# Chunked state-space scan: the sum of skip and state terms moves from TensorE to VectorE

## The chip, the cores and the metric

One core of one Trainium2 chip runs the whole program. The metric is device time in microseconds: the median of the runs of a kernel. For the kernel before it is 1407.31 us (three runs, 1407.27 to 1408.05).

## The reference, cut to what matters

The program is four layers on x, a 1 x 2048 x 256 tensor, each with a layer norm before and after it and a residual: local and global attention, a mixture of experts, a Mamba2 layer (in_proj, a short convolution, a chunked scan, out_proj), and an MLP with 4-bit weights. The change lies in the scan:

```
x_in  = x / dt[..., None]
y_ssm = ssd_chunk_scan(x_in * dt[..., None], -dt, Bm, Cm, CHUNK)   # CHUNK = 128
#   Y_diag = einsum('bcshn,bczhn,bhcsz,bczhp->bcshp', Cm, Bm, Lm, X)      within a chunk
#   Y_off  = einsum('bcshn,bchpn,bhcs->bcshp', Cm, states, exp(A_cum))    from the state before the chunk
Du    = D[None, None, :, None] * x_in
yf    = (y_ssm + Du).reshape(b, L, D_INNER)
out   = einsum('bld,ed->ble', yf * silu(z + z_bias), out_proj_w)
```

There are 64 heads of 8 channels (512 in all), 8 groups of heads that share B and C of 64 states, and 16 chunks of 128 positions. For every chunk yf = Y_diag + Y_off + Du.

## The kernel before, in words

Each layer is one or more blocks in which every engine runs its own instruction stream, written out by hand; semaphores order them, and each engine takes its instructions in order. The scan is the function `scan`. All its loops are unrolled: 16 chunks c, and in each chunk 8 steps s, one for every group of 8 heads, with n = 8c + s. Arrays are transposed: channels on partitions, positions along the free axis, so the 512 channels are four tiles of 128 x 128 for a chunk. The names below are those of the profile.

In step s of chunk c the engines do this:

- TensorE (PE): `difference(n + 2)` (L2269) writes the exponents of the step after next to one of two PSUM buffers (sc_D); it first waits until ScalarE has taken step n's out of it. Then comes one half of `within`, which sums one tile m of yf in PSUM (sc_Yd): in odd steps half 0, in even steps half 1. A call of `within` covers two steps of masks (a pair). Half 0 starts the sum: two products with the identity (L2314) bring in the skip term (tile m of xc) and the state term (tile 4 + m of xc); both halves add sixteen small products with the masks of two steps (L2320; a 32-bit product appears as two rows of a matmul and two of a weight load). After that comes the step's side work for the next chunk: `gathered` in step 0 (L2292), `turn_b` in step 1 (L2251), `turn_x` in step 2 (L2258), `from_state` in steps 3 and 4 (L2300, to sc_Yo), `products` of C and B in steps 5 and 6 (L2281, to sc_W).
- ScalarE (ACT): the exponential of step n (L2234), 128 x 1024, into one of six mask buffers (four in y, two in sc_exm); after step 2's `state_out` (L2222, the new state for `from_state`), after step 3's `turned_b`, after step 4's `turned_x` (L2203), and after step 7's `products_out` (L2213), two copies of C·B that the next chunk's masks need. `state_out` stands ahead of the exponential of step 3, `turned_x` ahead of that of step 5, and `products_out` ahead of the next chunk's first exponential.
- VectorE (DVE): the mask of step n (L2170, `scalar_tensor_tensor`), when its exponential is there. After step 0's it multiplies sc_Yo by the gain and writes the state term to xc (L2176); after step 1's `state(c)`, two operations on the state (L2137, L2145), of which the second waits for the first; after step 2's `combine(c - 1)` (L2152, sc_Yd of the chunk before times the gate); after step 3's `decayed(c + 1)` (L2127); after step 5's `skipped(c + 1)` (L2159), which multiplies xc by the skip factor in place.
- GpSimd (POOL) masks the two copies of C·B; the SP queue loads the exponents' inputs, the gain and the skip factors of the next chunk. The gain of a chunk is loaded when L2176 of the chunk before is done (`yo_used`), its skip factors when L2159 is (`dx_ready`).

The tail (`tail`, the output projection and the MLP) is a block of its own and starts when all engines have left the scan; its first load is that of out_proj's weights (L2445).

Of the kernel before, what the change touches and what calls it, by code (L numbers as in the profile page):

```python
# [11 lines left out]
ALU = mybir.AluOpType  # L12
# [1530 lines left out]
XT = DI // P  # L1543
# [486 lines left out]
def scan(nc, g, xc, z, decT, diff):  # L2030
# [3 lines left out]
    with ExitStack() as ctx:  # L2034
        sem = lambda n: nc.alloc_semaphore(f"sc_{n}")
# [22 lines left out]
        Yo, Yd = pb("Yo", [P, XT, P]), pb("Yd", [P, XT, P])  # L2058
# [2 lines left out]
             "own", "zeroed", "tb_done", "t_done", "xm_ready", "xd_ready", "bt_ready", "cb_done", "cb_copied", "cbm_ready",  # L2061
             "st_done", "s_scaled", "st_used", "sn_ready", "yo_done", "yo_used", "diff_done", "exp_done", "m_ready",
             "yd_done", "comb", "dx_ready")]
        gain_in, skip_in = sem("gain_in"), sem("skip_in")
        last_in = sem("last_in")
        NG8 = NC * SG

        def cols(c):
            return slice(c * P, (c + 1) * P)

        with nc.Block() as block:

            @block.sync
            def _(sp):
                def load_rep(a, dst, c, done):
                    src = g.rep_dram[a, :, c, :, :].rearrange("h i n -> h (i n)")
                    sp.dma_start(dst.rearrange("p i n -> p (i n)"),
                                 src.unsqueeze(1).to_broadcast([VH // XT, VP, XT * P])).then_inc(done, 16)

                for k in range(2):  # L2080
                    src = g.last_dram.rearrange("(i k j) c -> k i (j c)", k=2, j=GV)[k, :, :]
                    sp.dma_start(last[k * SN:(k + 1) * SN, :, :, :].rearrange("p i j c -> p i (j c)"),
                                 src.unsqueeze(0).to_broadcast([SN, XT, GV * NC])).then_inc(last_in, 16)
                load_rep(0, gain, 0, gain_in)
                load_rep(1, skip, 0, skip_in)
                for c in range(NC):
                    for m in range(4):
                        pair = 4 * c + m
                        if pair + DR // 2 < NG8 // 2:
                            sp.wait_ge(diff_done, 2 * pair + 2)  # L2090
                            diff.load_dm(sp, g, pair + DR // 2)
                        if m == 1 and c + 1 < NC:
                            sp.wait_ge(yo_used, c + 1)
                            load_rep(0, gain, c + 1, gain_in)
                        if m == 2 and c + 1 < NC:
                            sp.wait_ge(dx_ready, c + 1)
                            load_rep(1, skip, c + 1, skip_in)
                        if m == 3 and c + 2 < NC:
                            sp.wait_ge(diff_done, 2 * pair + 2)
                            diff.load_dl(sp, g, c + 2)  # L2100
# [16 lines left out]
            @block.vector  # L2117
            def _(dve):
                for op in (Sc[:, :, :], Sn[:, :, :]):
                    dve.memset(op, 0.0).then_inc(zeroed, 1)  # L2120
                dve.wait_ge(zeroed, 2)

                def decayed(c):
                    dve.wait_ge(t_done, c + 1)
                    if c:
                        dve.wait_ge(st_done, c)
                    dve.tensor_tensor(Xd[:, :].rearrange("p (h v) -> p h v", v=VP),  # L2127
                                      W[0][:, :].rearrange("p (h v) -> p h v", v=VP),
                                      decT[:, c, :].unsqueeze(2).to_broadcast([P, VH, VP]), ALU.mult
                                      ).then_inc(xd_ready, 1)  # L2130

                def state(c):
                    if c == 0:
                        dve.wait_ge(last_in, 32)
                    else:
                        dve.wait_ge(st_used, c)
                    dve.tensor_tensor(Ss[:, :, :].rearrange("p i (j v) -> p (i j) v", v=VP),  # L2137
                                      Sc[:, :, :].rearrange("p i (j v) -> p (i j) v", v=VP),
                                      last[:, :, :, c:c + 1].rearrange("p i j a -> p (i j) a")
                                      .to_broadcast([P, XT * GV, VP]), ALU.mult).then_inc(s_scaled, 1)  # L2140
                    dve.wait_ge(s_scaled, c + 1)
                    dve.wait_ge(st_done, c + 1)
                    if c:
                        dve.wait_ge(sn_ready, 2 * c)
                    dve.tensor_tensor(Sc[:, :, :], Ss[:, :, :],  # L2145
                                      W[0][:, 0:XT * SN].rearrange("p (i n) -> p i n", n=SN),
                                      ALU.add).then_inc(st_used, 1)

                def combine(c):
                    dve.wait_ge(yo_used, c + 1)  # L2150
                    dve.wait_ge(yd_done, 4 * c + 4)
                    dve.tensor_tensor(z[:, :, cols(c)], z[:, :, cols(c)], Yd[:, :, :], ALU.mult).then_inc(comb, 1)  # L2152

                def skipped(c):

                    x = xc[:, 0:XT, cols(c)]
                    dve.wait_ge(t_done, c + 1)
                    dve.wait_ge(skip_in, 16 * (c + 1))
                    dve.tensor_tensor(x, x, skip, ALU.mult).then_inc(dx_ready, 1)  # L2159

                decayed(0)
                skipped(0)
                for c in range(NC):
                    u = c % 2
                    for s in range(SG):
                        n = c * SG + s
                        if s < 2:
                            dve.wait_ge(cbm_ready, 2 * c + s + 1)
                        dve.wait_ge(exp_done, n + 1)
                        dve.scalar_tensor_tensor(out=EX[n % ER], in0=EX[n % ER], scalar=1.0,  # L2170
                                                 in1=CBm[:, u, s % 2, s // 2, :].unsqueeze(1).to_broadcast([P, GV, P]),
                                                 op0=ALU.min, op1=ALU.mult).then_inc(m_ready, 1)
                        if s == 0:
                            dve.wait_ge(yo_done, c + 1)
                            dve.wait_ge(gain_in, 16 * (c + 1))
                            dve.tensor_tensor(xc[:, XT:2 * XT, cols(c)], gain, Yo[:, :, :],  # L2176
                                              ALU.mult).then_inc(yo_used, 1)
                        if s == 1 and c + 1 < NC:
                            state(c)
                        if s == 2 and c:  # L2180
                            combine(c - 1)
                        if s == 3 and c + 1 < NC:
                            decayed(c + 1)
                        if s == 5 and c + 1 < NC:
                            skipped(c + 1)
                combine(NC - 1)
# [59 lines left out]
            def _(pe):  # L2246
# [57 lines left out]
                def within(pair, half):  # L2304
                    c, m = divmod(pair, 4)
                    if half == 0:
                        pe.wait_ge(m_ready, 2 * pair + 2)
                        if m == 0:
                            if c:
                                pe.wait_ge(comb, c)  # L2310
                            pe.wait_ge(dx_ready, c + 1)
                            pe.wait_ge(yo_used, c + 1)
                        for part in (m, XT + m):
                            pe.matmul(Yd[:, m, :], g.ident[:, :], xc[:, part, cols(c)], start=(part == m), stop=False,  # L2314
                                      skip_group_check=True)
                    for j in range(2 * half, 2 * half + 2):
                        for q in range(4):
                            n = 2 * pair + q // 2
                            w0 = (4 * m + q) * QW + WINDOW[j]
                            mm = pe.matmul(Yd[32 * q:32 * q + 32, m, :], Xm[:, c % 2, w0:w0 + 32],  # L2320
                                           EX[n % ER][:, 4 * (q % 2) + j, :], start=False, stop=(j == 3),
                                           skip_group_check=True)
                    if half:
                        mm.then_inc(yd_done, 1)
# [577 lines left out]
```

## Time and profile before

| | |
|---|---|
| median of 3 runs | 1407.31 us |
| the profiled execution, its own time | 1404.0 us |
| its span, first to last instruction | 1402.2 us |
| busy share of the span, PE / DVE / ACT / POOL | 86% / 54% / 43% / 15% |
| the scan's stretch | about 767 to 1027.4 us |

The span is the time between the first and the last instruction in the profile; 1.8 us of the execution lie around it. A row of the timeline gives the start, the length, the engine, the line of the kernel, the operation, what is written from what and how many instructions stand together; in brackets the idle time of the engine just before it and what ended it. Starts and lengths are in us from the span's start.

### The profile page before, as it was taken

The page shows a single profiled execution, that of the slowest core. Times are in us where ns is not written, and L with a number is a line of the kernel's source. Part 1 is how long each engine was busy: PE and PEld are TensorE (multiplying, and loading weights), DVE is VectorE, ACT ScalarE, POOL GpSimd, SP SyncE. Part 2 cuts the span into 40 slices and gives each one's busy share as a digit, 9 for nine tenths or more (in the row PEclk, how much of TensorE's full clock was granted, in tenths as well). Part 3 has the DMA queues.
Part 4 walks back from the last instruction along what each step waited for, and adds up shares of the span by engine and source line. Part 5 has one row for each costly group of instructions (what it writes and reads, how often), then busy time and mean ns, then how long its engine had stood idle before and what let it go on. Part 6 is the DMA issues. An engine that isn't in the chain of part 4 may idle for free. (4 is left out here: it accounts for less than half of the span.)

```text
span 1402.2 us, 23572 instructions
## 1 busy us (share of the span) xinstructions
PE 1210.2 (86%) x8855; PEld 757.8 (54%) x8904; DVE 751.2 (54%) x1455; ACT 598.8 (43%) x984; POOL 210.6 (15%) x356
## 2 busy tenths in 40 slices
PE   6958889735999999278895899999989999999998
PEld 5835556423656666123342566666665455565557
DVE  5759867417321111359698678887767911111114
ACT  2436678323211222164786666776733311111112
POOL 5621372250440000312000010000000000000000
PEclk9979999776999999678997999999999999999999
DMA  4765445419310111320300111111151100000001
GB/s 141 201 184 125 105 109 116 96 36 382 137 61 27 45 45 42 127 71 10 57 0 15 45 38 38 45 45 39 36 160 50 47 0 0 0 1 1 0 0 60
DMA packets 91670, 95.99 MB, mean 68 GB/s; under 512 B 28158, under 2 KB 73246, under 8 KB 91566
## 3 DMA queue, kind: packets, MB, share of 16 engines
q1 hardware_dynamic: 88494, 90.21, 22.7%
q0 software_dynamic: 3072, 4.36, 1.2%
q8 instruction: 70, 1.15, 0.4%
q14 instruction: 34, 0.28, 0.1%
HBM read 64.86 MB, written 24.83 MB: 64 GB/s over the span
## 5 line engine op out<-in xcount | busy, mean ns | idle before, releaser
L2699 ACT ACTIVATE tl_gelu<-tl_G 128x512 f32<-128x512 f32 x64 | 38.2, 597 | 248.1 <-PE tl_U L2750 248.1
L2170 DVE SCALAR_TENSOR_TENSOR y<-y,sc_CBm 128x1024 f32<-128x1024 f32 x86 | 104.0, 1220 | 32.8 <-ACT y L2234 32.8
L2750 PE MATMUL tl_G<-tl_xT,tl_w1T 128*128 128x512 f32 x256 | 120.3, 592 | 0.0
L2750 PE MATMUL tl_U<-tl_xT,tl_w1T 128*128 128x512 f32 x256 | 120.3, 592 | 0.0
L1997 PE MATMUL si_B<-si_xnT,si_wT 128*128 128x512 f32 x256 | 115.3, 611 | 5.0 <-ACT ss_z L1928 4.4
L2269 PE MATMUL sc_D<-x 128*128 128x512 bf16 x208 | 66.4, 383 | 36.5 <-PEq L1641 14.3
L2552 DVE SCALAR_TENSOR_TENSOR ss_z<-tl_gelu,tl_U 128x512 f32<-128x512 f32 x32 | 22.0, 687 | 136.9 <-ACT tl_gelu L2699 136.9
L2234 ACT ACTIVATE y<-sc_D 128x1024 f32<-128x1024 f32 x86 | 86.4, 1029 | 7.4 <-PE sc_Yd L2320 6.6
L1997 PEld LDWEIGHTS si_B<-si_xnT,si_wT 128*128 128x128 f32 x256 | 49.4, 196 | 71.5 <-issue 59.9
L634 DVE TENSOR_REDUCE loc_nmax<-loc_psS 128x2 f32<-128x512 f32 (+1 forms) x128 | 79.6, 663 | 13.7 <-PE loc_psS L753 13.6
L1512 PE MATMUL ex_bank<-ex_wgu,ex_xnT 128*128 x184 | 82.9, 593 | 0.6 <-ACT ex_xnT L1397 0.6
L2750 PEld LDWEIGHTS tl_U<-tl_xT,tl_w1T 128*128 128x128 f32 x256 | 48.7, 190 | 61.2 <-issue 61.2
L1335 DVE TENSOR_TENSOR ex_xnT<-ex_silus,ex_bank 128x512 f32<-128x512 f32 x23 | 15.8, 687 | 109.4 <-ACT ex_silus L1412 109.4
L2750 PEld LDWEIGHTS tl_G<-tl_xT,tl_w1T 128*128 128x128 f32 x256 | 48.4, 190 | 39.4 <-issue 36.7
L726 ACT ACTIVATE y<-loc_psX 128x1024 f32<-128x1024 f32 x64 | 65.5, 1023 | 2.5 <-PE loc_psX L772 1.0
L2552 DVE SCALAR_TENSOR_TENSOR tl_hid<-tl_gelu,tl_U 128x512 f32<-128x512 f32 x32 | 21.9, 683 | 72.6 <-ACT tl_gelu L2699 72.6
L2767 PE MATMUL tl_O<-tl_w2T,tl_hid 128*128 128x256 f32 x256 | 60.6, 380 | 0.1
L718 ACT ACTIVATE qst<-loc_psM 32x512 bf16<-32x512 f32 x64 | 37.7, 589 | 50.6 <-PE loc_psM L762 49.9
L2767 PEld LDWEIGHTS tl_O<-tl_w2T,tl_hid 128*128 128x128 f32 x256 | 48.3, 190 | 18.7 <-issue 12.9
L2170 DVE SCALAR_TENSOR_TENSOR sc_exm<-sc_exm,sc_CBm 128x1024 f32<-128x1024 f32 x42 | 50.7, 1220 | 13.9 <-ACT sc_exm L2234 13.9
L2767 PE MATMUL tl_O<-tl_w2T,ss_z 128*128 128x256 f32 x256 | 58.0, 379 | 0.0
L2320 PE MATMUL sc_Yd<-y,sc_Xm 128*32 128x128 f32 x1376 | 55.0, 279 | 0.0
(369 smaller groups left out, 2351.4 us busy)
## 6 DMA issues: line engine op xcount, KB each, us to landing
ex_wgu<-in_L_ffn_gate_up_proj SPq DMA_DIRECT2D x8, 1024.0 KB, 14.0
qst<-rest_qk SPq DMA_DIRECT2D x30, 256.0 KB, 4.5
kst<-rest_qk SPq DMA_DIRECT2D x30, 256.0 KB, 4.3
rest_qk<-parts SPq DMA_DIRECT2D x24, 256.0 KB, 3.1
vall<-vrow SPq DMA_DIRECT2D x34, 128.0 KB, 2.5
ex_wd<-in_L_ffn_down_proj SPq DMA_DIRECT2D x8, 512.0 KB, 12.3
sc_gain<-rest_rep SPq DMA_DIRECT2D x16, 256.0 KB
sc_skip<-rest_rep SPq DMA_DIRECT2D x16, 256.0 KB, 3.7
```

Of the source, the lines that this page charges most:

```text
L634: dve.tensor_reduce(out=nmax[:, s, 2 * p:2 * p + 2], in_=psS[(2 * n + p) % 3][:, :, lo:hi], axis=AX.X, op=ALU.max, negate=True).then_inc(m ...
L726: act.activation(probs[:, n % 2, :, :, :], psX[:, :, :, :], ACT.Exp, scale=HD ** -0.5).then_inc(exp_done, 1)
L1512: mm = pe.matmul(banks[2 * v + half][:, :], xsT[:, v, c, :], wgu[:, bass.ds(e, 1), c, half * FI:(half + 1) * FI] .rearrange("p e n -> p (e ...
L1997: mm = pe.matmul(B[k % 4][:, :], wT[:, c, w0:w0 + P], xnT[:, c, q * 512:(q + 1) * 512], start=(c == 0), stop=(c == CT - 1))
L2170: dve.scalar_tensor_tensor(out=EX[n % ER], in0=EX[n % ER], scalar=1.0, in1=CBm[:, u, s % 2, s // 2, :].unsqueeze(1).to_broadcast([P, GV, P ...
L2234: act.activation(EX[n % ER].rearrange("p h n -> p (h n)"), D0[n % 2][:, :, :].rearrange("p a n -> p (a n)"), ACT.Exp).then_inc(exp_done, 1)
L2269: mm = pe.matmul(D0[n % 2][:, k, :], dl[:, c % 2, s, :], dm[:, n % DR, 4 * k:4 * k + 4, :], start=True, stop=True)
L2320: mm = pe.matmul(Yd[32 * q:32 * q + 32, m, :], Xm[:, c % 2, w0:w0 + 32], EX[n % ER][:, 4 * (q % 2) + j, :], start=False, stop=(j == 3), sk ...
L2552: dve.scalar_tensor_tensor(out=hid[q % 2][:, j, :], in0=gelu[:, n % 2, :], scalar=FP4_SCALE, in1=U[n % 2][:, :], op0=ALU.mult, op1=ALU.mul ...
L2699: act.activation(gelu[:, n % 2, :], G[n % 2][:, :], ACT.Gelu_apprx_tanh).then_inc(gelu_ready, 1)
L2750: mm = pe.matmul(bank[:, :], w1T[:, i, c, j * P:(j + 1) * P], xT[:, q % 2, c, :], start=(c == 0), stop=(c == CT - 1))
L2767: mm = pe.matmul(O[t % 2][:, 0:H], hid[q % 2][:, k, (j // 4) * P:(j // 4 + 1) * P], w2T[:, k, :], start=(k == 0), stop=(k == MT - 1))
```

## The change

After VectorE has written the state term of a chunk (L2176), it adds it onto the skip term, in place, in one operation over the four tiles (128 x 512). TensorE then starts each tile's sum with one identity product in place of two, and waits in the first `within` of a chunk for the new semaphore in place of the two of the terms.

```
+        terms_added = sem("terms_added")
...
                             dve.tensor_tensor(xc[:, XT:2 * XT, cols(c)], gain, Yo[:, :, :],
                                               ALU.mult).then_inc(yo_used, 1)
+                            dve.wait_ge(dx_ready, c + 1)
+                            dve.wait_ge(yo_used, c + 1)
+                            dve.tensor_tensor(xc[:, 0:XT, cols(c)], xc[:, 0:XT, cols(c)], xc[:, XT:2 * XT, cols(c)],
+                                              ALU.add).then_inc(terms_added, 1)
...
                         if m == 0:
                             if c:
                                 pe.wait_ge(comb, c)
-                            pe.wait_ge(dx_ready, c + 1)
-                            pe.wait_ge(yo_used, c + 1)
-                        for part in (m, XT + m):
-                            pe.matmul(Yd[:, m, :], g.ident[:, :], xc[:, part, cols(c)], start=(part == m), stop=False,
-                                      skip_group_check=True)
+                            pe.wait_ge(terms_added, c + 1)
+                        pe.matmul(Yd[:, m, :], g.ident[:, :], xc[:, m, cols(c)], start=True, stop=False,
+                                  skip_group_check=True)
```

## Rows read from the trace of the kernel before

**Rows 1.** Busy time of the engines in the scan and in one part.

```profile
core 0: us, PE busy (x) PEld busy (x) DVE busy (x) ACT busy (x) POOL busy (x), PEclk, DMA share, GB/s
767.00:1028.00 261.00, 233.52 (x3264) 160.20 (x3312) 201.51 (x224) 173.48 (x240) 22.19 (x33) 0.98 0.14 40
...
875.00:890.00 15.00, 13.74 (x201) 9.28 (x204) 11.81 (x15) 10.40 (x15) 1.22 (x2) 1.00 0.14 43
```

**Rows 2.** Waits in the scan, 784 to 1026: us in total, times, longest.

```profile
ACT sc_CBm L2213 <- PE sc_W L2281: 36.1, 15, 2.4
...
DVE y L2170 <- ACT y L2234: 29.1, 22, 2.4
...
PE sc_D L2269 <- ACT y L2234: 10.2, 20, 1.4
```

**Rows 3.** Timeline of one chunk, steps 0 to 3, up to PE's wait in step 3.

```profile
871.17 1.95 ACT L2234 ACTIVATE y<-sc_D 128x1024 f32<-128x1024 f32 x2
...
872.30 1.22 DVE L2170 SCALAR_TENSOR_TENSOR y<-y,sc_CBm 128x1024 f32<-128x1024 f32 x1 [2.24 <-ACT y L2234]
...
872.34 0.59 PE L2269 MATMUL sc_D<-x 128*128 128x512 bf16 x2 [0.64 <-ACT y L2234]
...
873.44 0.68 DVE L2176 TENSOR_TENSOR ss_xc<-sc_gain,sc_Yo 128x512 f32<-128x512 f32 x1
...
874.04 1.22 DVE L2170 SCALAR_TENSOR_TENSOR y<-y,sc_CBm 128x1024 f32<-128x1024 f32 x1
...
875.18 0.42 DVE L2137 TENSOR_TENSOR sc_Ss<-sc_Sc,sc_last 128x256 f32<-128x256 f32 x1
...
875.63 0.42 DVE L2145 TENSOR_TENSOR sc_Sc<-sc_Ss,sc_W 128x256 f32<-128x256 f32 x1
...
876.08 0.85 ACT L2222 ACTIVATE sc_Sn<-sc_Sc 64x256 f32<-64x256 f32 x2 [1.42 <-DVE sc_Sc L2145]
...
876.96 1.02 ACT L2234 ACTIVATE y<-sc_D 128x1024 f32<-128x1024 f32 x1
...
878.12 0.59 PE L2269 MATMUL sc_D<-x 128*128 128x512 bf16 x2 [0.26 <-ACT y L2234]
```

**Rows 4.** The same chunk on to the next chunk's first mask.

```profile
878.55 0.61 PE L2314 MATMUL sc_Yd<-ss_xc,ident 128*128 128x128 f32 x4
...
880.41 1.03 ACT L2234 ACTIVATE sc_exm<-sc_D 128x1024 f32<-128x1024 f32 x1
...
881.86 0.59 PE L2269 MATMUL sc_D<-x 128*128 128x512 bf16 x2
...
882.64 0.69 DVE L2159 TENSOR_TENSOR ss_xc<-ss_xc,sc_skip 128x512 f32<-128x512 f32 x1
...
884.05 0.11 PEld L2269 LDWEIGHTS sc_D<-x 128*128 128x128 bf16 x2
...
885.81 0.60 PE L2269 MATMUL sc_D<-x 128*128 128x512 bf16 x2
...
885.92 1.08 ACT L2213 ACTIVATE sc_CBm<-sc_W 128x512 f32<-128x512 f32 x2 [2.40 <-PE sc_W L2281]
...
886.89 1.95 ACT L2234 ACTIVATE y<-sc_D 128x1024 f32<-128x1024 f32 x2
...
888.03 1.23 DVE L2170 SCALAR_TENSOR_TENSOR y<-y,sc_CBm 128x1024 f32<-128x1024 f32 x1 [2.42 <-ACT y L2234]
```

**Rows 5.** Timeline of the last chunk: step 3, and the last pair.

```profile
1017.91 0.69 DVE L2152 TENSOR_TENSOR ss_z<-ss_z,sc_Yd 128x512 f32<-128x512 f32 x1
...
1018.67 0.52 PEld L2314 LDWEIGHTS sc_Yd<-ss_xc,ident 128*128 128x128 f32 x4 [0.85 <-DVE y L2170]
...
1024.66 0.52 PEld L2314 LDWEIGHTS sc_Yd<-ss_xc,ident 128*128 128x128 f32 x4 [0.22 <-DVE y L2170]
```

**Rows 6.** The chain that ended last, where the scan ends; start, us, what.

```profile
1027.48 3.81 DMA tl_wT<-in_L_attn_out_proj_w
```

**Rows 7.** The identity products, grouped: busy us, mean ns of one.

```profile
L2314 PE MATMUL sc_Yd<-ss_xc,ident 128*128 128x128 f32 x256 | 39.2, 275 | 0.4 <-issue 0.4
```

## The prediction

> **What bounds the kernel now.** I read the page's chain of waits first, to see what ends last. It runs from the scan's end into the tail: the load of out_proj's weights starts at 1027.48, when the scan is over, and TensorE (PE) waits for it [rows 6]. So each microsecond that the scan gains or loses moves the end by one. Then the busy time by stretches: in 15 us of the scan's even part PE is busy 13.74, VectorE (DVE) 11.81, ScalarE (ACT) 10.40, and the granted clock is full, 2.4 GHz [rows 1]. No engine is full, so waits between engines set the pace. The table of waits names three that return in every chunk: ACT waits for PE's C·B products, 2.4 us each time; DVE waits for the next chunk's first exponential; PE waits for exponentials before it may write exponents again [rows 2].
>
> The timeline of a chunk puts them in order. A chunk takes 15.73 us, from DVE's first mask at 872.30 to the next at 888.03 [rows 3, 4]. One closed path fills it:
>
> - DVE and ACT, 872.30 to 878.12, 5.82 us: mask 0, gain product (873.44), mask 1 (874.04), the two operations on the state (875.18, 875.63), then ACT's `state_out` (876.08) and, behind it in ACT's queue, the exponential of step 3 (876.96). Only then may PE write the exponents of step 5, at 878.12; it had stood idle for 0.26 us [rows 3].
> - PE, 878.12 to 885.92, 7.80 us: steps 3 to 6 without such a wait, up to the last C·B product, for which ACT has waited 2.40 us [rows 4].
> - ACT, 885.92 to 888.03, 2.11 us: two copies, then the first exponential, which releases DVE and PE [rows 4]. PE's step 7 lies beside it and ends in an idle time, 0.64 us in the row of the chunk before [rows 3].
>
> The point for this change: DVE, with 2.42 us idle at the end of the chunk [rows 4], has none in the first part. There its instructions are the path.
>
> **The change, part by part.** *The added operation.* It goes right behind the gain product and ahead of mask 1 and the state, into the first part of the path. The nearest row has its shape, 128 x 512 in 32 bits with both inputs and the output in SBUF: the skip product, 0.69 us [rows 4]. It waits for the gain product just ahead of it. How an operation follows one that it waits for is seen at the state: 875.18 + 0.42 = 875.60, the next starts at 875.63, so 0.03 after the end. One that needn't wait starts before the end: the gain product takes 0.68 from 873.44, and mask 1 starts at 874.04, 0.08 early [rows 3]. So the addition starts at 873.44 + 0.68 + 0.03 = 874.15, and mask 1 at 874.15 + 0.69 - 0.08 = 874.76 in place of 874.04: **0.72 us later**. Bounds: 0.60 if the wait cost nothing and it went at the gain product's own pace (873.44 to 874.04), 0.76 if it also lost a little to its second wait. I take 0.72, since both halves of it have a row.
>
> Queued behind it on DVE are mask 1, the state and all that follows. The state ends at 876.77 in place of 876.05, `state_out` and the exponential of step 3 follow at once, and PE's write of step 5's exponents moves from 878.12 to 878.84. PE can't fill that time: its queue is in order, and it was idle before this write already [rows 3].
>
> By the Trainium skill ("VectorE: DVE Perf Modes", section "The DRAIN you can't avoid") a semaphore after each operation costs nothing extra, since the pipeline drains between operations anyway. The pairs above disagree: 0.03 us after the end with the wait, 0.08 before it without. By that rule the addition would cost 0.60.
>
> *The removed products.* The profile shows 256 rows of identity products, two for each, so 128; 64 of them go, four in each chunk [rows 7]. Four rows take 0.61 us at 0.275 each, so they follow each other by (0.61 - 0.275) / 3 = 0.112, and one product (two rows) is worth 0.22 us [rows 4, 7]. A second reading agrees: step 5, with a pair of them, lasts from 881.86 to 884.05, 2.19 us; step 6, with the same side work and none, from 884.05 to 885.81, 1.76; half of the difference is 0.215 [rows 4]. Bounds: 0.18 if PE's sequencer gives part back at the junction, 0.28 if a product is worth half of its two rows' full lengths, 2 x 0.275 / 2. I take 0.22.
>
> They go from steps 1, 3, 5 and 7. The one in step 1 lies ahead of PE's wait in step 3 and lengthens that wait. The one in step 7 lies beside ACT's copies and lengthens the 0.64 of idle time. Only those in steps 3 and 5 lie in the second part: **2 x 0.22 = 0.44 us**.
>
> *What is late next.* In step 5 PE waits for the exponential of step 5, which stands behind `turned_x`, and so behind DVE's work of step 3; it moves with DVE by 0.72. It ended at 881.44; PE took 0.14 from an exponential's end to its write in step 3 (876.96 + 1.02 to 878.12), so it could have begun at 881.58, and began at 881.86: 0.28 to spare [rows 3, 4]. After the change PE comes 0.72 - 0.22 = 0.50 later, the exponential allows 0.72 - 0.28 = 0.44. It still just doesn't bind, by 0.06. The new wait of PE binds nowhere: the addition ends at 874.84, and the product that waits for it comes after 878.12. The loads of gain and skip factors are released by the same two operations as before, the gain product unmoved and the skip product with DVE; the addition releases none.
>
> *The sum.* A chunk gets 0.72 - 0.44 = **0.28 us longer**, 16.01 in place of 15.73. That holds in the fifteen chunks with a state (the first too, where PE waits on the state itself). In the last one DVE is the path by another way: `combine` at 1017.91 releases PE's products of step 3, idle for 0.85; it comes 0.72 later, the product saved there gives back 0.22, and the one of the last pair, which waits for DVE's last mask, another 0.22 [rows 5]: 0.28 again. 16 x 0.28 = **4.5 us**. The profiled execution would go from 1404.0 to 1408.5. The median of the runs lies 3.3 above that execution; I carry the difference over: 1407.3 + 4.5 = **1411.8 us**. With both ends of both terms a chunk changes by 0.60 - 0.56 = +0.04 to 0.76 - 0.36 = +0.40, the whole by 0.6 to 6.4, so 1407.9 to 1413.7.
>
> **The rivals.** *Cost and gain cancel.* If the addition follows at the pace of an operation that needn't wait, it costs 0.60, and a chunk grows by 0.60 - 0.44 = 0.16, in all 2.6: 1409.9. With products worth 0.28 it would be 0.6. The drain rule of the Trainium skill's VectorE page, above, speaks for this case. For it in the rows: DVE shows such a pace between most pairs; against it: this pair does have a wait, and the one pair of that kind shows its price [rows 3]. What differs by less than 0.2% (2.8 us) a measurement here can't tell from no change.
>
> *PE is the bound, and it gets faster.* PE is busy 92% in the even part [rows 1]. If its idle 0.26 before step 3 were only a hole in the record, and it ran its stream without waiting there, the added operation would be hidden and the products of steps 1, 3 and 5 saved: 16 x 0.66 = 10.6 us, 1396.7. The point from which it decides: DVE's chain would have to end more than 0.72 earlier than PE needs it, at step 3. Against it: the wait is in the table with ACT's exponential as releaser, and the times match to 0.14 us [rows 2, 3].
>
> *Step 5 becomes a second stop.* If `turned_x` or the exponential of step 5 slips by 0.3 more than the addition itself, the step waits for it, and the saving of step 3 is lost: 0.72 - 0.22 = 0.50 a chunk, 8.0 us, 1415.3. For it: the margin is 0.06; against it: the next operations of DVE and ACT follow each other without gaps, so nothing adds to the delay.
>
> **How the numbers follow.** The path as read (0.6 to 6.4, mostly 3 to 6) gets 0.66, cancelling 0.21, PE as the bound 0.07, the second stop 0.06. Slower by over 0.2% takes the forecast and the second stop, 0.72; within 0.2% the cancelling, 0.21; faster 0.07. The range goes from 1407.6, which takes in cancelling, to 1414.2, a little above the sum's upper end.
>
> **What would show it.** In the changed profile: chunks of 16.0 us (DVE's first masks); an addition of 0.69 us that starts 0.71 after the gain product; PE's wait before step 3's write at 0.26 + 0.72 + 0.22 = 1.2 us in place of 0.26; 128 rows of identity products; ACT's wait for C·B about 0.44 shorter, at 2.0, since its own queue moves by 0.72 and PE's products by 0.28. I am wrong in the path if PE's wait in step 3 doesn't grow, in a size if it grows and a chunk is still at 15.8 or at 16.2, and in the second stop if a wait of PE for ACT appears in step 5.

## The result, and the profile after

The changed kernel takes 1415.33 us (median of 5 runs, 1413.11 to 1415.87) against 1407.31 us (5 runs, 1406.93 to 1409.88): the ratio is 1.0057, 95% interval 1.0043 to 1.0071, so 8.0 us slower. The sign was forecast; 8.0 in place of 4.5 us was not, and 1415.3 lies above the range.

The profiled execution of after is 1415.87 us, its span 1414.2. It differs from the profiled execution before by 11.9 us, and not all of that is the change: VectorE's first operation of the scan stands at 769.93 in place of 767.34, so 2.6 us arise in layers that the change doesn't touch, and about 1.0 comes after the scan. From that first operation to the start of the last `combine` the scan takes 267.51 us in place of 259.19. This **8.3 us** is what has to be explained, and the scan is compared below by this stretch.

Its parts can be read from the starts of the gain product, one in each chunk. Before, they follow each other by 15.73 us. After, the first chunk takes **18.45**, every other one **16.08 or 16.09**, but for one of 16.43; from the last product to the last `combine` it is 11.83 in place of 11.50. So 16 times 0.35 makes 5.6, the first chunk adds 18.45 - 16.08 = 2.4, the odd one 0.35: together 8.3. The first three starts after:

```profile
781.64 0.68 DVE L2177 TENSOR_TENSOR ss_xc<-sc_gain,sc_Yo 128x512 f32<-128x512 f32 x1
...
800.09 0.68 DVE L2177 TENSOR_TENSOR ss_xc<-sc_gain,sc_Yo 128x512 f32<-128x512 f32 x1
...
816.18 0.68 DVE L2177 TENSOR_TENSOR ss_xc<-sc_gain,sc_Yo 128x512 f32<-128x512 f32 x1
```

The first part of a chunk in the trace after, from the first mask to the next chunk's first mask (start, length, engine, line, operation; in brackets the idle time ahead and what ended it), answers to [rows 3, 4]:

```profile
879.37 1.22 DVE L2171 SCALAR_TENSOR_TENSOR y<-y,sc_CBm 128x1024 f32<-128x1024 f32 x1 [1.96 <-ACT y L2239]
...
880.51 0.68 DVE L2177 TENSOR_TENSOR ss_xc<-sc_gain,sc_Yo 128x512 f32<-128x512 f32 x1
...
881.30 0.69 DVE L2181 TENSOR_TENSOR ss_xc<-ss_xc 128x512 f32<-128x512 f32 x1
...
881.91 1.22 DVE L2171 SCALAR_TENSOR_TENSOR y<-y,sc_CBm 128x1024 f32<-128x1024 f32 x1
...
883.95 0.86 ACT L2227 ACTIVATE sc_Sn<-sc_Sc 64x256 f32<-64x256 f32 x2 [2.22 <-DVE sc_Sc L2146]
884.83 1.02 ACT L2239 ACTIVATE y<-sc_D 128x1024 f32<-128x1024 f32 x1
...
886.00 0.59 PE L2274 MATMUL sc_D<-x 128*128 128x512 bf16 x2 [1.29 <-ACT y L2239]
...
888.29 1.03 ACT L2239 ACTIVATE sc_exm<-sc_D 128x1024 f32<-128x1024 f32 x1
...
889.51 0.59 PE L2274 MATMUL sc_D<-x 128*128 128x512 bf16 x2
...
893.35 1.09 ACT L2218 ACTIVATE sc_CBm<-sc_W 128x512 f32<-128x512 f32 x2 [2.18 <-PE sc_W L2286]
...
895.45 1.22 DVE L2171 SCALAR_TENSOR_TENSOR y<-y,sc_CBm 128x1024 f32<-128x1024 f32 x1 [1.96 <-ACT y L2239]
```

Read the closed path of the prediction along it. From mask 0 to PE's write in step 3: 886.00 - 879.37 = 6.63 in place of 5.82, +0.81. From there to the last C·B product: 893.35 - 886.00 = 7.35 in place of 7.80, -0.45. ACT's copies and first exponential: 2.10 in place of 2.11. The sum is 16.08. The +0.81 is the addition: mask 1 starts 1.40 after the gain product, where it was 0.60 [rows 3]. The forecast had 0.72, because the addition should have started 0.71 after the product; it starts 0.79 after it, 0.11 behind its end.

The added and the halved instructions, grouped in the scan (busy us, mean ns of one, idle time before them), against [rows 7]:

```profile
L2181 DVE TENSOR_TENSOR ss_xc<-ss_xc 128x512 f32<-128x512 f32 x16 | 11.1, 693 | 2.0 <-DVE ss_xc L2177 0.5
...
L2317 PE MATMUL sc_Yd<-ss_xc,ident 128*128 128x128 f32 x128 | 25.1, 278 | 1.8 <-DVE y L2171 1.8
```

The waits of the scan after, 784 to 1036 (us in total, times, longest), against [rows 2]:

```profile
ACT sc_CBm L2218 <- PE sc_W L2286: 32.7, 15, 2.2
DVE y L2171 <- ACT y L2239: 29.4, 31, 2.9
...
PE sc_D L2274 <- ACT y L2239: 21.5, 20, 1.3
```

PE's wait for exponentials has doubled, from 10.2 to 21.5 us: the new idle time is ahead of step 3's write. Over the whole span DVE is as busy as before (54%), and PE, which got less work, is down from 86% to 85%:

```profile
PE 1202.5 (85%) x8727; PEld 747.0 (53%) x8776; DVE 762.0 (54%) x1471; ACT 596.7 (42%) x984; POOL 210.5 (15%) x356
```

The first chunk is the one place of the scan's loop where the clock differs. There PE waits for the state itself ahead of `turn_x`, before for 1.16 us:

```profile
781.71 0.66 PE L2258 MATMUL sc_W<-ident,ss_xc 128*128 128x128 f32 x4 [1.16 <-DVE sc_Sc L2145]
```

and after for 1.95:

```profile
785.10 0.77 PE L2263 MATMUL sc_W<-ident,ss_xc 128*128 128x128 f32 x4 [1.95 <-DVE sc_Sc L2146]
...
787.13 1.01 PE L2274 MATMUL sc_D<-x 128*128 128x512 bf16 x2 [1.25 <-ACT y L2239]
```

Step 3's pair of products takes 1.01 us; in later chunks the same pair takes 0.59. The stretch from 786 to 794 us shows the clock (us, then busy us of PE, PEld, DVE, ACT, POOL with instructions, granted clock, DMA share, GB/s), before:

```profile
786.00:794.00 8.00, 7.15 (x100) 4.75 (x100) 5.13 (x6) 5.53 (x8) 1.22 (x2) 1.00 0.16 43
```

and after:

```profile
786.00:794.00 8.00, 6.82 (x58) 4.37 (x63) 5.34 (x7) 5.30 (x8) 0.00 (x0) 0.60 0.11 36
```

Granted 1.00 is 2.4 GHz; 0.60 over the stretch means that most of it ran at 1.2 GHz. In smaller stretches the low clock lies from 785.5 to 792.3, from just behind that idle time on. The scan starts 2.6 us later in the trace after, so the counts of the two rows aren't those of the same work; they are shown for the clock.

### The profile page after: what moved, and what is told of

Read it like the earlier page. It is cut to its first block and busy times, and to the rows that moved or that the text cites. A ratio compares the mean times of both kernels' runs of the same rounds, so it can differ in the third digit from the quotient of the medians.

```text
span 1414.2 us, 23333 instructions
## 1 busy us (share of the span) xinstructions
PE 1202.5 (85%) x8727; PEld 747.0 (53%) x8776; DVE 762.0 (54%) x1471; ACT 596.7 (42%) x984; POOL 210.5 (15%) x356
```

## The experiments

Three questions were open: whether the two terms of the sum are what they were said to be, why the addition starts 0.11 and not 0.03 behind the product, and why the first chunk takes 18.45. Diffs are against the changed kernel where nothing else is said. "Scan" is the stretch defined above (259.19 before, 267.51 after).

**The saving alone**, one product a tile and no addition (`one_product_no_add`):

```
-  dve.tensor_tensor(xc[:, 0:XT, cols(c)], ..., ALU.add).then_inc(terms_added, 1)
...
+  pe.wait_ge(dx_ready, c + 1)
+  pe.wait_ge(yo_used, c + 1)
+  for part in (m,):
```

> TensorE's half of the change alone: one identity product a pair, no addition; the state term is left out of the sum. Theory (closed path through VectorE's state, ScalarE's exponential of step 3 and TensorE's steps 3 to 6): the products of steps 3 and 5 count, 2 x 0.22 a chunk, those of steps 1 and 7 vanish in TensorE's waits: chunks of 15.29 us in place of 15.73, 16 x 0.44 = 7.0 us faster, about 1400.3. Rival (TensorE's stream is the bound and never really waits): four products count, 0.88 a chunk, 14 us faster, 1393. Rival (the products are hidden altogether): 1407.

Measured: 1398.82 us beside 1406.12 of the kernel before, ratio 0.9955 (0.9939 to 0.9971). A chunk takes 15.29, the scan 252.05. 15.73 - 15.29 = 0.44: the saving is 2 x 0.22 a chunk, as in the sum. Two gain products that follow each other:

```profile
872.12 0.68 DVE L2176 TENSOR_TENSOR ss_xc<-sc_gain,sc_Yo 128x512 f32<-128x512 f32 x1
...
887.41 0.68 DVE L2176 TENSOR_TENSOR ss_xc<-sc_gain,sc_Yo 128x512 f32<-128x512 f32 x1
```

**The cost alone**, the addition with both products left in place (`add_two_products`):

```
+  for part in (m, XT + m):
+      pe.matmul(Yd[:, m, :], g.ident[:, :], xc[:, part, cols(c)], start=(part == m), ...)
```

> VectorE's half alone: the addition as in the changed kernel, both identity products kept, so the state term enters the sum twice. Theory: the addition lies wholly on the path, and with the 0.80 us that it took in the changed kernel's trace a chunk takes 16.53 us; 16 x 0.80 = 12.8 slower, and 2.4 more in the first chunk if TensorE's clock falls there again: about 1422.5. Rival (the changed kernel lost by its new wait on TensorE or by the in-place write, not by VectorE's time): no more than the 8 us of the changed kernel.

Measured: 1421.91 beside 1406.12, ratio 1.0117 (1.0094 to 1.0141). A chunk takes 16.53, so the addition costs 0.80 and not 0.72, and the two halves add up: 15.73 - 0.44 + 0.80 = 16.09:

```profile
865.36 0.68 DVE L2177 TENSOR_TENSOR ss_xc<-sc_gain,sc_Yo 128x512 f32<-128x512 f32 x1
...
881.88 0.68 DVE L2177 TENSOR_TENSOR ss_xc<-sc_gain,sc_Yo 128x512 f32<-128x512 f32 x1
```

The first chunk takes 18.90, again 2.37 more than the others, so the loss there belongs to the addition and not to the products taken away.

**The first chunk without the addition** (`first_chunk_as_before`; in chunk 0 PE adds both terms, as before):

```
+  if c:
       dve.wait_ge(dx_ready, c + 1)
       dve.wait_ge(yo_used, c + 1)
       dve.tensor_tensor(... ALU.add).then_inc(terms_added, 1)
...
+  for part in (m,) if c else (m, XT + m):
```

> The changed kernel, but in chunk 0 no addition and two identity products as before. Theory of the clock: in the changed kernel's first chunk the longer idle time of TensorE lets its clock fall to 1.2 GHz, which costs 2.4 us once; without the addition there the granted clock stays at 2.4 GHz from 779 on, chunk 0 takes 15.73 in place of 18.45, and the time is 2.7 less than the changed kernel's, about 1412.6. Rival (the long first chunk has another cause, such as a late load or instruction fetch): chunk 0 keeps 2 us of its excess, 1415.

Measured: 1413.27 beside 1406.12, ratio 1.0048 (1.0030 to 1.0065). Chunk 0 takes 15.73, the others 16.08; the scan is 264.43, 5.24 over before, which is 15 x 0.35. The clock stays full:

```profile
786.00:794.00 8.00, 7.85 (x105) 5.38 (x106) 7.08 (x7) 5.05 (x9) 0.00 (x0) 1.00 0.15 44
```

This takes the cause and the clock away together. The next one takes away the idle time and leaves the addition.

**The idle time of the first chunk filled** (`filler_in_first_chunk`): seven more identity products, whose sums are overwritten, in front of `turn_x(1)`:

```
+  if n == 2:
+      for _ in range(7):
+          pe.matmul(Yd[:, 0, :], g.ident[:, :], xc[:, 0, cols(1)], start=True, stop=True, ...)
```

> The changed kernel with seven more identity products in step 2 of chunk 0, 1.5 us of work in TensorE's 1.95 us of idle time there; their sums are overwritten before use. Theory of the clock: TensorE is busy where it sat idle, its clock stays at 2.4 GHz, chunk 0 takes about 16.1 us in place of 18.45 and the time is about 2.4 less, 1413.0, though the addition is still there. Rival (the first chunk's loss is not the clock's): work added, 1415.3 or more.

Measured: 1412.48 beside 1406.12, ratio 1.0051 (1.0033 to 1.0069). Chunk 0 takes 16.09, like the rest; the scan is 265.14, 2.37 less than after, although PE has more to do:

```profile
786.00:794.00 8.00, 7.71 (x103) 5.17 (x104) 7.15 (x7) 5.33 (x9) 0.00 (x0) 1.00 0.16 44
```

So the 2.4 us are the clock's, and in this kernel the clock stays up once that idle time is filled. The intervals of the times of these two and of after overlap; the 2.4 us rest on the starts in the traces.

**The product without PSUM** (`product_from_sbuf`), to see whether the 0.11 comes from the gain product's input in PSUM; this kernel leaves out the state term:

```
-  dve.tensor_tensor(xc[:, XT:2 * XT, cols(c)], gain, Yo[:, :, :],
+  dve.tensor_tensor(xc[:, XT:2 * XT, cols(c)], gain, gain,
```

> The changed kernel with the gain product taking the gain twice in place of gain and sc_Yo, so that it reads SBUF alone; the state term is left out. Both waits of the addition stay. Theory B (what reads PSUM lets its follower start later): the addition starts 0.72 to 0.73 after the product, 0.03 after its end, and a chunk takes about 16.02. Theory A (the two waits): still 0.11 after the end.

Measured, one run each: 1413.48 beside 1405.39. The addition still starts 0.79 after the product:

```profile
877.87 0.68 DVE L2177 TENSOR_TENSOR ss_xc<-sc_gain 128x512 f32<-128x512 f32 x1
878.66 0.69 DVE L2181 TENSOR_TENSOR ss_xc<-ss_xc 128x512 f32<-128x512 f32 x1
```

The first chunk takes 18.42 and the others 16.08. The input in PSUM is not the cause.

**One wait at the addition** (`one_wait_at_add`): the wait for the skip term, long satisfied, goes ahead of the gain product, so that the addition has only the one for its predecessor.

```
   if s == 0:
+      dve.wait_ge(dx_ready, c + 1)
       dve.wait_ge(yo_done, c + 1)
       ...
-      dve.wait_ge(dx_ready, c + 1)
       dve.wait_ge(yo_used, c + 1)
```

> The changed kernel with the wait for the skip term moved from the addition to the gain product ahead of it, so that the addition has one wait in place of two. In the changed kernel the addition starts 0.79 us after the gain product, 0.11 after its end, where pairs of other operations show 0.03. Theory A (the second wait costs 0.08): 0.71. Theory B (the end of the product that reads sc_Yo from PSUM is seen later): still 0.79, chunks of 16.08.

Measured, one run each: 1412.45 beside 1405.39; the addition starts 0.71 after the product and 0.03 after its end:

```profile
877.71 0.68 DVE L2178 TENSOR_TENSOR ss_xc<-sc_gain,sc_Yo 128x512 f32<-128x512 f32 x1
878.42 0.69 DVE L2181 TENSOR_TENSOR ss_xc<-ss_xc 128x512 f32<-128x512 f32 x1
```

Every chunk takes 16.01, the first one too, and the scan 263.61, 4.42 over before. The clock stays full without a filler:

```profile
786.00:794.00 8.00, 6.88 (x97) 4.66 (x100) 6.66 (x8) 5.75 (x8) 0.00 (x0) 1.00 0.15 44
```

**Both once more** (`changed_again`, `one_wait_again`), since whether the clock falls in one chunk could be chance:

> The changed kernel itself, a second profiled execution, to see whether its long first chunk returns. Theory (TensorE's clock falls in chunk 0 each time that its idle time there is long enough): the first chunk takes 18.4 to 18.5 us again, at a granted clock near half in 786 to 794. Rival (chance of the one execution): 16.08 us at full clock.

> The changed kernel with one wait at the addition, a second profiled execution. In the first one chunk 0 took 16.01 us at full clock, though TensorE's idle time there is only 0.08 shorter than in the changed kernel. Theory (that length of idle time lies on the edge): 16.01 again or 18.4, with the changed kernel's again at 18.4; rival (chance from one execution to the next): the two kernels fall in either order.

Measured, one run each: 1414.39 and 1411.15 beside 1405.47. The changed kernel shows 18.42 again in the first chunk and a scan of 267.47; the other shows 16.02 there and 263.66. The stretch of the changed kernel, whose scan starts 1.4 us earlier in this execution, so that less of the slow time lies in it:

```profile
786.00:794.00 8.00, 8.00 (x76) 5.01 (x74) 6.20 (x7) 4.54 (x7) 0.00 (x0) 0.70 0.14 42
```

**The two waits in the other order** (`waits_swapped`), which leaves both at the addition:

```
-  dve.wait_ge(dx_ready, c + 1)
   dve.wait_ge(yo_used, c + 1)
+  dve.wait_ge(dx_ready, c + 1)
```

> The changed kernel with the addition's two waits in the other order: first for the gain product, then for the skip term. With one wait the addition started 0.03 after the product's end, with two 0.11. The second operation on the state has two or three waits and shows 0.03; there the wait for the operation just ahead stands first. Theory (the order decides): the addition starts 0.71 after the gain product's start, chunks of 16.01, and no long first chunk. Rival (a second wait costs 0.08 in either order): 0.79, chunks of 16.08 and a first chunk of 18.4.

Measured, one run each: 1409.64 beside 1404.17. VectorE's rows of a chunk:

```profile
874.24 1.22 DVE L2171 SCALAR_TENSOR_TENSOR y<-y,sc_CBm 128x1024 f32<-128x1024 f32 x1 [1.80 <-ACT y L2239]
875.38 0.68 DVE L2177 TENSOR_TENSOR ss_xc<-sc_gain,sc_Yo 128x512 f32<-128x512 f32 x1
876.09 0.69 DVE L2181 TENSOR_TENSOR ss_xc<-ss_xc 128x512 f32<-128x512 f32 x1
876.70 1.22 DVE L2171 SCALAR_TENSOR_TENSOR y<-y,sc_CBm 128x1024 f32<-128x1024 f32 x1
...
890.25 1.23 DVE L2171 SCALAR_TENSOR_TENSOR y<-y,sc_CBm 128x1024 f32<-128x1024 f32 x1 [1.81 <-ACT y L2239]
```

The addition starts at 0.71, a chunk takes 890.25 - 874.24 = 16.01, the first chunk 16.02, and the scan 263.66: 4.47 over before, where the forecast's sum was 4.5. Nothing but the order of two waits separates this kernel from the changed one.

**The addition behind the state** (`add_behind_state`), out of the part that DVE holds up:

```
-  (the addition and its two waits, behind the gain product)
   if s == 1 and c + 1 < NC:
       state(c)
+  if s == 1:
+      dve.wait_ge(dx_ready, c + 1)
+      dve.wait_ge(yo_used, c + 1)
+      dve.tensor_tensor(... ALU.add).then_inc(terms_added, 1)
```

> The changed kernel with the addition behind the two operations on the state in step 1 in place of ahead of mask 1. Theory (what costs is the addition's place ahead of the state): the state, state_out and the exponential of step 3 come as early as before, so TensorE's write in step 3 does too; the saving of 0.44 a chunk would show whole, but the addition now delays mask 2, combine and decayed by about 0.3, and with them turned_x and the exponential of step 5, which then allows TensorE's write only 0.03 later than before in place of 0.22 earlier. So a chunk is 0.19 to 0.44 shorter than before, 15.3 to 15.55, and the clock holds in chunk 0: 1399 to 1403.5, faster than before. Rival (the addition costs VectorE's time wherever it stands): no better than the changed kernel, 16.08 a chunk.

Measured: 1403.40 beside 1406.26, ratio 0.9985 (0.9972 to 0.9999). A chunk takes 15.51, the scan 255.82. Here the addition starts before the operation ahead of it has ended, and the state no longer waits for it; step 5 is now the stop:

```profile
874.02 0.42 DVE L2146 TENSOR_TENSOR sc_Sc<-sc_Ss,sc_W 128x256 f32<-128x256 f32 x1
...
874.36 0.68 DVE L2184 TENSOR_TENSOR ss_xc<-ss_xc 128x512 f32<-128x512 f32 x1
...
876.52 0.59 PE L2275 MATMUL sc_D<-x 128*128 128x512 bf16 x2 [0.49 <-ACT y L2240]
...
879.09 1.03 ACT L2240 ACTIVATE sc_exm<-sc_D 128x1024 f32<-128x1024 f32 x1
...
880.26 0.59 PE L2275 MATMUL sc_D<-x 128*128 128x512 bf16 x2
```

The exponential of step 5 ends at 880.12 and PE writes at 880.26, the 0.14 that the prediction found between the two. The second stop of the rivals is real; it is reached in this kernel, and a chunk gains 0.22 of the 0.44.

The expectation that the clock holds in chunk 0 was wrong. It fell here too, for 3.4 us from 1.5 us after the first mask on, ahead of `turn_x`:

```profile
778.00:786.00 8.00, 6.91 (x56) 3.97 (x54) 7.74 (x10) 5.41 (x10) 0.00 (x0) 0.79 0.12 38
```

It cost nothing that the starts show (chunk 0 takes 15.28): the slower products lie in what was PE's idle time ahead of `turn_x`, of which 0.18 is left.

**The gain product early** (`product_early`, against the kernel before): the next chunk's product moves to step 7, where DVE waits for the next exponential anyway.

```
-  if s == 0:
-      (wait for yo_done and gain_in, gain product)
+  if s == 2 and c == 0:
+      state_term(0)
...
+  if s == 7 and c + 1 < NC:
+      dve.wait_ge(cb_done, c + 2)
+      state_term(c + 1)
```

> The kernel before with two identity products, no addition, and the gain product of the next chunk moved to the end of a chunk, behind TensorE's last product of C and B (in chunk 0 it stands behind mask 2). Theory: VectorE's first part gets 0.60 shorter, so TensorE no longer waits in step 3 (0.26) and becomes the path there; a chunk takes 15.47 in place of 15.73, about 4 us less in all, 1402. Rival (the state does not set TensorE's start in step 3): 15.73, no change.

Measured: 1401.68 beside 1406.26, ratio 0.9968 (0.9958 to 0.9979). A chunk takes 15.45, the scan 254.65: taking 0.60 off DVE's first part brings 0.28, about PE's idle 0.26 ahead of step 3 [rows 3], and then PE's own work is the path.

**Both terms early** (`terms_early`): the changed kernel with gain product and addition of the next chunk in step 7 (the diff above, with the addition in `state_term`).

> The changed kernel with both the gain product and the addition of the next chunk at the end of a chunk, behind TensorE's last product of C and B, in the 2.1 us in which ScalarE copies and takes the first exponential. Theory: the addition costs nothing there, VectorE's first part is 0.60 shorter than before the change, TensorE is the path through steps 0 to 6 and each of its saved products of steps 1, 3 and 5 counts: 0.26 + 0.66 = 0.92 at best, 0.75 if the exponential of step 5 stops it; chunks of 14.8 to 15.0 and 1392 to 1395, faster than both. Rival (VectorE is full and shifts the cost to the next chunk's first mask): 15.5 or more.

Measured: **1393.11 beside 1406.26, ratio 0.9907 (0.9886 to 0.9927)**. This beats both kernels; a chunk takes 15.00, the scan 247.74. The end of one chunk and the first part of the next:

```profile
867.87 1.08 ACT L2223 ACTIVATE sc_CBm<-sc_W 128x512 f32<-128x512 f32 x2 [2.15 <-PE sc_W L2291]
867.93 0.68 DVE L2165 TENSOR_TENSOR ss_xc<-sc_gain,sc_Yo 128x512 f32<-128x512 f32 x1
868.53 1.67 POOL L2111 TENSOR_SCALAR_AFFINE_SELECT sc_CBm<-sc_CBm 128x512 f32<-128x512 f32 x2 [13.33 <-ACT sc_CBm L2223]
868.72 0.99 DVE L2168 TENSOR_TENSOR ss_xc<-ss_xc 128x512 f32<-128x512 f32 x1
...
875.28 0.59 PE L2279 MATMUL sc_D<-x 128*128 128x512 bf16 x2
...
877.86 1.03 ACT L2244 ACTIVATE sc_exm<-sc_D 128x1024 f32<-128x1024 f32 x1
...
879.03 0.59 PE L2279 MATMUL sc_D<-x 128*128 128x512 bf16 x2
```

Both operations lie beside ACT's copies of C·B and its first exponential, in DVE's idle time. PE no longer waits for ACT ahead of step 3's write (no bracket at 875.28), and step 5 starts 0.14 after its exponential (878.89 to 879.03): that exponential is the stop now. The expectation had 15.73 - 0.92 = 14.81 without this stop and 15.73 - 0.75 = 14.98 with it; 15.00 was measured.

## Why the prediction was right about the path and wrong about the size

- **The closed path**: right. The change was read as 0.72 on the part that ends with PE's write in step 3, less the products of steps 3 and 5. The addition alone and the saving alone, each run by itself, moved a chunk by +0.80 and -0.44, and together by +0.35.
- **The saving**: right, 0.44 forecast and measured (a chunk of 15.29; in the trace after, PE's part is 7.35 in place of 7.80, 0.45 less).
- **What is late next**: right. Step 5's margin was to be 0.06; after, its exponential ends at 889.32, PE could begin at 889.46 and begins at 889.51, 0.05. PE's wait in step 3 was to be 1.2 and is 1.29. ACT's wait for C·B was to be 2.0 and is 2.18: the forecast moved ACT's queue by the whole 0.72, but it came later by less, since the exponential of step 6 follows that of step 5 after 0.90 (888.29 to 889.19) and not after 1.10 (880.41 to 881.51) as before.
- **"How an operation follows one that it waits for"**: this step failed. It took 0.03 from the state's pair, 875.60 to 875.63 [rows 3]. The addition has 0.11. The state's second operation has the wait for its predecessor first; the addition was given it last, behind one that had long been satisfied. With the waits swapped, or one of them moved away, the 0.03 is there. The forecast allowed for "a little" at a second wait and set 0.76 as the upper bound; 0.80 was measured. That is 0.08 a chunk, about 1.2 us of the 8.3.
- **"That holds in the fifteen chunks with a state (the first too ...)"**: this failed as well, and is the larger part: 2.4 us. The first chunk was treated like the others. There PE has no masks of a chunk before to work on, and it waits for the state directly; the addition lengthened that idle time from 1.16 to 1.95 us, and PE's clock fell to 1.2 GHz behind it. The sum had no term for the clock.
- **The odd chunk**, 0.35: in after, the addition of the eleventh chunk starts 0.46 after the product's end. The same addition is late by the same 0.35 in the repeat, with both products, with the filler and with the product from SBUF; it isn't late where the first chunk has no addition, nor with the waits in another order or place. So it goes with the instruction stream of VectorE and not with chance. Its wait for the product is over at 945.59, as early as in the other chunks (this wait has a record of its own in the trace, the sequencer's EVENT_SEMAPHORE of L2180), so the delay lies between that and the start. In all five traces a load of instructions, 8 KB on queue q14, starts 0.66 to 0.68 us behind the late start; in the kernels where the addition isn't late that load starts 1.17 us behind it, 0.62 ahead of it, or more than 5 us away. That fits an instruction that came late; no run tests it, and the cause stays open.

```profile
944.85 0.68 DVE L2177 TENSOR_TENSOR ss_xc<-sc_gain,sc_Yo 128x512 f32<-128x512 f32 x1
...
945.98 0.69 DVE L2181 TENSOR_TENSOR ss_xc<-ss_xc 128x512 f32<-128x512 f32 x1 [0.46 <-DVE ss_xc L2177]
```

In the kernels whose addition waits as the state's second operation does, which gave the price, the scan grew by 4.42 and 4.47 us, and the sum had said 4.5. The 2.4, the 1.2 and the 0.35 make up the 3.8 between that 4.5 and the 8.3, to 0.1. A median could not have told these parts apart; the starts of one operation in each chunk did.

Of the **rivals**, "cost and gain cancel" needed an addition at 0.60 and falls at 0.80. The Trainium skill ("VectorE: DVE Perf Modes", section "The DRAIN you can't avoid"), whose rule stood behind that rival, says of eight copies in a row that a semaphore after each costs nothing extra; for the operations here the trace disagrees, with 0.03 or 0.11 us behind the end where there is a wait and 0.08 before it where there is none. "PE is the bound" falls at the saving alone, which gave 0.44 and not 0.66 a chunk. "A second stop" forecast 1415.3, the measured time, by a mechanism that didn't act: no wait appeared in step 5 of the changed kernel, and its 0.50 a chunk was never there. That the number fits is an accident.

## What to carry to other kernels

What an added operation costs is decided by where it stands in its engine's queue: the same addition and the same saved products gave +8.0 us ahead of the state, -2.9 behind it (its interval only just leaves out no change), and -13 when addition and gain product both lay in the idle time at the end of a chunk. Follow the closed path through the engines and put the new work on the engine's idle stretch, not beside the operation whose result it takes. Give an operation that follows its producer that wait first, and look at the start-up chunk by itself: it has idle time that the steady chunks don't have.

## What the runs showed of the hardware

- **Order of waits.** Two VectorE operations of which the second waits for the first: 0.03 us between end and start where that wait is first or alone, 0.11 where it is the last of two. Without such a wait the second starts 0.08 before the end of the first. The trace shows where the 0.08 goes: the first wait has no record of its own, the second is one of the sequencer's, ahead of the operation. In the changed kernel that record (L2180, the wait for the product) stands at 881.23, behind the product's end at 881.19, and the addition starts 0.04 after the record's end; with the waits swapped it is the satisfied wait, which stands at 874.38, ahead of the product's start.
- **The clock in a chunk with idle time.** Behind `turn_x` of the first chunk the clock fell to 1.2 GHz in all four runs whose idle time ahead of it was 1.95 us and in none of the three where it was 1.88. The next wait of PE, 1.19 to 1.26 against 1.37 or 1.38, lies behind the fall. With the filler the clock stayed up. In every trace the clock had risen to 2.4 GHz 1.8 to 1.9 us ahead of the first mask, so the runs don't differ in that. But that idle time isn't all: in the four kernels `one_product_no_add`, `add_behind_state`, `product_early` and `terms_early`, with at most 0.18 us of it, the clock fell earlier in that chunk, for 3.4 us (granted 0.79 over 778 to 786), with no loss in the chunk. What the chip weighs there is not shown; a forecast from the idle time alone would have been a guess.
- **Two engines at once.** In the fastest kernel the addition takes 0.99 us beside GpSimd's masking of C·B, and 0.69 in the changed kernel, and GpSimd's pair takes 1.67 in place of 1.22 [rows 1]. The Trainium skill ("SBUF — State Buffer", section "Who interferes with whom") says that a VectorE instruction with two SBUF inputs contends with a GpSimd instruction that reads SBUF, and that what they share is an exclusive lock. The rows agree with taking turns: of GpSimd's pair the first operation keeps its 0.63 us (868.53 to 869.16); the addition, which starts 0.19 behind it, ends 0.55 after it; the second takes 1.08 and ends 0.49 after the addition. What is left of each by then is a little shorter than the operation alone (0.69 and 0.63), so they may overlap in part. In chunk 0, with nothing on GpSimd beside it, the addition of this kernel takes 0.69 too.
